# A graph network's first edge stage: four gathers for every group, no columns copied on chip

### Which function is being tuned?

```python
h = jnp.maximum(_layernorm(x), 0.0)
# layer 1
msg_in = jnp.concatenate([x[src], x[dst], edge_attr], axis=-1)      # x is h here
hid = jax.nn.relu(msg_in @ msg_W1 + msg_b1)
messages = hid @ msg_W2 + msg_b2
aggregated = jax.ops.segment_sum(messages, dst, num_segments=x.shape[0])
# update, layer norm, residual; then layer 2:
z = jax.nn.leaky_relu(x_l[src] + x_r[dst], 0.2)
e = jnp.einsum('ehc,hc->eh', z, att)                               # softmax over each target's edges
out = jax.ops.segment_sum(alpha[:, :, None] * x_l[src], dst, num_segments=n)
```

### Which lines change?

`picked` now is false for every group. GpSimd issues four gathers for every group instead of three in every fourth. `placed`, `pick_columns` and `fetch_picked` return at once, so the copies into `lone`, the register loads of their places, the fetch of the ids and the conversion of the ids go. TensorE's product with `lone` goes, and the addition takes all 512 columns in every group. The second edge stage is not touched.

```diff
 def picked(k, g):
 
-    return g % V == V - 1 and U <= g < k.groups - 1
+    return False
```

### What did one profiled run look like?

One profiled execution on the slowest core, in us unless ns is written; L12 is line 12 of the kernel. 1 busy time (PEld: TensorE's weight loads), 2 busy tenths in 40 slices (PEclk: granted clock), 3 DMA queues, 4 the chain that ended last, 5 costly groups with the idle time before them and its releaser, 6 DMA issues.

```text
span 4767.9 us, 79829 instructions
## 1 busy us (share of the span) xinstructions
PE 3447.5 (72%) x20476; PEld 2697.9 (57%) x20476; DVE 2746.1 (58%) x15541; ACT 2403.2 (50%) x10534; POOL 2913.2 (61%) x3084
## 2 busy tenths in 40 slices
PE   4877877777777777777757777767767677766766
PEld 3666656666666666666635555555555555555554
DVE  3555555555555555555536656665655665666566
ACT  3555555555555555555534444444444444444444
POOL 5666666666666666666466666666666666666664
PEclk7677677777777777777877778778777877788778
DMA  5334334444344434444322222222222222222221
GB/s 154 113 113 114 113 113 113 116 113 115 113 114 113 115 113 113 114 115 112 86 76 72 73 70 74 72 71 71 73 71 72 72 73 72 72 72 73 72 72 46
DMA packets 346428, 441.47 MB, mean 93 GB/s; under 512 B 162341, under 2 KB 202755, under 8 KB 345967
## 3 DMA queue, kind: packets, MB, share of 16 engines
q1 hardware_dynamic: 248511, 237.34, 17.2%
q0 software_dynamic: 97056, 198.77, 16.0%
q10 hardware_dynamic: 400, 0.20, 0.0%
HBM read 415.94 MB, written 20.07 MB: 91 GB/s over the span
## 4 chain that ended last, share of the span: by engine, by line
PE 28%; DVE 25%; another core or an unknown queue 19%; issue 16%; ACT 9%; DVEq 2%; DMA 0%; ACTq 0%; SPq 0%; POOL 0%; POOLq 0%
DVE lone L905 8%; PE bank L2361 6%; PE bank L2369 6%; PE bank L2376 4%; DVE m_pre L1723 3%; PE bank L1623 3%; PE bank L2385 2%; DVE t_new L2498 2%; ACT t_a_row L2418 2%; ACT t_a_edge L2404 2%; DVEq L901 2%; ACT t_pen L2423 2%; DVE m_hot L1712 2%; DVE m_hot_t L1710 1%
## 5 line engine op out<-in xcount | busy, mean ns | idle before, releaser
L956 POOL DMA_INDIRECT t_ring<-tab_l,src_t x1564 | 1481.7, 947 | 893.5 <-issue 418.0
L944 POOL DMA_INDIRECT m_ring<-tab_a,src_t x1469 | 1407.1, 958 | 908.5 <-issue 372.6
L1623 PE MATMUL bank<-w,m_attr_t 128*128 128x128 f32 x3128 | 815.4, 387 | 125.9 <-issue 118.8
L2361 PE MATMUL bank<-t_a_edge,t_ring 128*128 128x128 f32 x3128 | 564.9, 338 | 453.0 <-DVE t_cd L2511 329.1
L1623 PEld LDWEIGHTS bank<-w,m_attr_t 128*128 128x128 f32 x3128 | 685.6, 268 | 208.7 <-issue 160.4
L1680 ACT ACTIVATE lone<-HT 128x4 uint8 x6080 | 656.4, 192 | 262.9 <-issue 260.0
L2361 PEld LDWEIGHTS bank<-t_a_edge,t_ring 128*128 128x128 f32 x3128 | 504.9, 245 | 501.0 <-DVE t_cd L2511 362.6
L2404 ACT ACTIVATE t_a_edge<-bank 128x512 f32<-128x512 f32 x391 | 231.0, 591 | 1078.1 <-remote 570.1
L905 DVE COPY lone<-HT 128x4 uint8 x6080 | 538.7, 197 | 326.3 <-issue 323.0
L2369 PE MATMUL bank<-t_zt,att_wn 128*128 128x512 f32 x782 | 571.6, 822 | 20.7 <-DVE t_zt L2517 12.9
L1723 DVE TENSOR_TENSOR m_pre<-bank,m_ring 128x512 f32<-128x512 f32 (+1 forms) x391 | 256.4, 656 | 542.5 <-remote 413.9
(11 more groups left out here) (260 smaller groups left out, 5956.6 us busy)
## 6 DMA issues: line engine op xcount, KB each, us to landing
m_ring<-in_edge_attr_dram SPq DMA_DIRECT2D x390, 256.0 KB
t_rows<-dst_rows SPq DMA_DIRECT2D x196, 256.0 KB
m_rows<-dst_rows SPq DMA_DIRECT2D x196, 192.0 KB
t_ring<-tab_l,src_t POOLq DMA_INDIRECT x1564
m_ring<-tab_a,src_t POOLq DMA_INDIRECT x1469
m_win<-tab_b SPq DMA_DIRECT2D x391, 24.0 KB
t_win<-tab_r SPq DMA_DIRECT2D x391, 24.0 KB
tab_b<-n_b SPq DMA_DIRECT2D x47, 96.0 KB
```

The source lines that it names most:

```text
L944: pool.indirect_dma_start(out=r.got[u][0:rows, j, :], out_offset=None, in_=k.tab_a, in_offset=bass.IndirectOffsetOnAxis(ap=k.src_t[0:rows, ...
L956: pool.indirect_dma_start(out=r.got[u][0:rows, j, :], out_offset=None, in_=k.tab_l, in_offset=bass.IndirectOffsetOnAxis(ap=k.src_t[0:rows, ...
L1623: pe.matmul(p_hid[q % 2][:, e], lhsT=attr_t[q % 2][:, e], rhs=k.w1[:, 2, :], start=True, stop=False)
L2361: pe.matmul(p_nd[q % 2][:, 0:P], lhsT=r.got[g % r.deep][:, j, :], rhs=a_edge[q % 2][:, j, :], start=(j == 0), stop=(j == J - 1))
```

### How long did it take before?

| | |
|---|---|
| Time, median of 3 runs | 4775.25 us (4772.14 to 4782.66) |
| The profiled execution's own time | 4769.66 us |
| Its span in the trace | 4767.9 us |
| Granted TensorE clock, mean | 0.766 |
| PE busy (TensorE matmuls) | 3447.5 us, 72% |
| DVE busy (VectorE) | 2746.1 us, 58% |
| ACT busy (ScalarE) | 2403.2 us, 50% |
| POOL busy (GpSimd) | 2913.2 us, 61% |
| HBM traffic over the span | 91 GB/s |

### What did the forecast say?

TensorE's work was taken to set the first edge stage's pace: 190 fewer matmuls save 87 us, 12 us is given back for the extra gathers' traffic, making 75 us less, 4700 us, range 4570 to 4835.

### What happened to the run time?

Run time went up by 1.4%.

The kernel after took 4838.57 us (median of 6 runs, 4834.91 to 4852.83) against 4776.04 us (4772.14 to 4782.66): a ratio of 1.0137, 95% interval 1.012 to 1.0153, so about 63 us slower by the medians and 65 us by the ratio. The prediction had said 4700 us, faster.

A forecast was written before the change was run, and what follows sets the result against it.

The forecast's parts named there:

- GpSimd runs seven groups ahead and absorbs an additional gather in its waits: First edge stage: four gathers need 5.03 us of a 5.90 us group; 12 us given back for the extra gathers' traffic.
- TensorE's work sets the time; less work, less time: First edge stage: group time follows TensorE's busy time times clock by 1.78; removing 190 matmuls saves 87 us.
- The real work of TensorE runs longer than its records: First stage: TensorE's semaphore frees VectorE's addition and a GpSimd gather together, 4.7 us after the last picked matmuls are shown.
- Most of the copies are hidden: First stage: most of the copies, about 2.2 us a group on VectorE with gaps, lie beneath TensorE's work.
- some more: First stage: possible further saving from earlier masks and additions where VectorE is late; no size given.
- the case that the copies set the pace: First stage: without copies, groups fall toward GpSimd's 5.03 us, up to 330 us less; no separate chance given.
- If the gathers pace the stage, +119 us, 4894 us: First stage: 95 gathers return to the path at 1.26 us each; strongest opposing case, slower given 0.26.

### Why was the prediction wrong?

**The cause of the 63 us.** The change swaps copies on VectorE and ScalarE for 95 indexed gathers on GpSimd, and the gathers cost more than the copies had. With the copies alone taken out, the kernel ran at 0.9837 of the time before, 78 us less. With the fourth gathers then put in as well it ran at 1.0126, 138 us more. Taking out TensorE's product after that moved it to 1.0137, 5 us and inside the intervals. -78 + 138 + 5 = +65 us, and 1.0137 x 4776 is 65 us more. With the gathers alone added to the kernel before, it was 94 us slower.

**"GpSimd runs seven groups ahead and absorbs an additional gather in its waits": this step failed.** It priced all 95 gathers at 12 us, for their traffic, an amount that no run shows; they measured 94 us with the copies in and 138 us without. The lead was read rightly. In the kernel after, between 40 and 1500 us, these are GpSimd's gathers and then VectorE's additions:

```profile
40.00:1500.00 1460.00, 915.17 (x962) 0.69 0.41 114
```

```profile
40.00:1500.00 1460.00, 160.31 (x233) 0.69 0.41 114
```

962 / 4 = 240.5 groups gathered, 233 added: 7.5 groups ahead, some 45 us. Nor is there a queue of late transfers: the last gather of the stage started at 2413.3 us, and the software queue then moved its bytes:

```profile
q0 software_dynamic: 39, 0.06, 13.0%
```

That is from 2413 to 2415 us; from 2418 to 2422 us no packet moved. So a gather's data is there long before its addition, and a gather costs 0.99 to 1.45 us all the same. A lead shows that an engine's results aren't awaited. It doesn't show that its work is free for the others. The price came to light when the number of gathers was varied.

**"TensorE's work sets the time; less work, less time": this step failed.** It had valued the product with the copied columns at 87 us, from TensorE's busy time times clock, which stood to the time of a group as 1 to 1.78 in both stages. Even by that rule the value was too high: 0.347 us is the duration of one matmul of the product, and neighbours overlap; their busy time is 36.7 us for 144, 0.255 us each, which makes 64 us. Measured, the product is worth nothing that can be told from zero: 1.0126 with and 1.0137 without it among four gathers, 0.9837 with and 0.9851 without it among three. The equal ratios of the two stages don't prove that TensorE is the limit; both stages have four gathers in a group or nearly four, which may be why they agree, but no run varied the second stage. With three gathers in every group TensorE did a group in 4.73 us at clock 0.81. And the clock, which I took as given, is not: the kernel with gathers added has TensorE's instructions of before and 0.69 in the first stage instead of 0.74. The 76% busy of before (1290.83 of 1700 us) was no ceiling either: with three gathers in every group it was 82% (1236.88 of 1500 us) at a higher clock. The Trainium skill, page "Perfetto Trace Analysis", section "Identifying the Most-Contended Engine", says that matmul busy share isn't a good measure of how close TensorE is to its limit; the trace agrees.

**"The real work of TensorE runs longer than its records": open.** What waits for TensorE may see it late. In the kernel after, the last matmul of the hidden layer (line 1628) is shown at 1046.93 us and nothing more of TensorE until 1051 us, while VectorE and ScalarE wait:

```profile
1046.93 0.22 PE L1628 MATMUL bank<-m_win,m_hot_t 96*128 96x128 bf16 x1
...
1047.84 0.94 POOL L944 DMA_INDIRECT m_ring<-tab_a,src_t  x1 [0.30 <-issue]
1049.83 0.28 ACT L1668 ACTIVATE m_part<-bank 128x129 f32<-128x129 f32 x1 [2.94 <-remote]
1050.68 0.22 DVE L1736 TENSOR_TENSOR acc<-acc,bank 128x64 f32 x1 [4.46 <-remote]
```

But from "it is seen late" I concluded "it is full", and that does not follow. Both waits are "remote", so the trace names nobody who ended them, and no run here shows where the 3 us went. The Trainium skill, page "Perfetto Trace Analysis", section "Summary: the profiler window per engine type", says that the shown end of a TensorE instruction is an estimate and that the time a semaphore takes to spread is hidden; the trace can't put these waits to TensorE's own work.

**"Most of the copies are hidden": wrong in size.** I gave their removal no amount, only "some more" than the 87 us. It measured 78 us with three gathers in every fourth group, and (1.0196 - 1.0126) x 4776 = 33 us with four throughout. In the kernel before, between 400 and 2100 us, the copies kept VectorE busy for 407.1 us and idle ahead of them for 251.6 us, (407.1 + 251.6) / 288 = 2.3 us a group; 0.196 us is how long one of them takes, and neighbours overlap. Of the 2.3 us, 78 / 380 = 0.21 us in each of the 380 groups with copies reached the end. So most is hidden indeed, but the small part that isn't was worth as much as the prediction's whole gain. For the case that the copies set the pace, the prediction let a group fall from 5.90 us to GpSimd's 5.03 us and gave up to 330 us; (5.90 - 5.03) x 391 is 340 us.

**"If the gathers pace the stage, +119 us, 4894 us": right in the cause, not in the reason.** Its price of 1.26 us a gather lay within the 0.99 to 1.45 us measured. But it took that price as GpSimd's busy time and gap on the path, and GpSimd busy for 1.47 us with something else at the same place cost 0.39 us, so that the sizes agree is in part luck. It also lacked the gain of the copies; with that it would have come to +119 - 78 = +41 us, or +119 - 33 = +86 us. Slower got a chance of 0.26 because GpSimd was idle more than a fifth of the stage and far ahead.

**What stays open** is how an indexed gather slows engines that don't wait for it. Against being its bytes: SyncE moving as many, from consecutive rows, cost nothing measurable (0.2 us at most). Against being GpSimd's time, or the wait ahead of the gather: clearing a tile for 1.47 us behind the same wait cost 0.39 us. Against being just any transfer that GpSimd issues: a plain one of 128 rows of 512 B behind the same wait cost 0.14 us, with intervals that overlap. These three come from other chips than the kernel that they are compared with, but 0.39 us is far from 1.45 us, which would be 138 us in all. Nor do the other engines' instructions grow much: the longest addition of VectorE is 693 ns before and after, and only the waits grow. Removing the waits that space the gathers of a group made the kernel 119 us slower by the ratio to before, of which some 33 us lie in the unchanged second stage, and the first stage 55 us longer in the profile, on another chip. Which resource the indexed gather and the other engines share, no run here shows, nor whether the lower clock carries a part of the slowdown or only follows it. A transfer of scattered rows by another path than GpSimd was not tried. Smaller gathers, which would tell whether the price goes by rows, were not tried.

### What carries over to other kernels?

An engine that runs far ahead and still idles can set the pace through what its instructions do to the others; before its work is priced at zero, add or remove some of it and measure. Here each indexed gather is worth 1.0 to 1.45 us although nobody waits for its data, so replacing gathers pays as long as the replacement costs less than that: the copies cost 33 to 78 us and saved 94 to 138 us. And a ratio of busy time to time that agrees in two stages is a hint to test, as both stages may share the true cause.

### What did the runs show of the hardware that was not expected?

- An indexed gather of 128 rows of 512 B from GpSimd costs the kernel 0.99 to 1.45 us although it is issued some 45 us ahead of its use; a plain transfer from GpSimd of as many bytes costs 0.14 us, one from SyncE nothing measurable.
- Spacing helps: with the waits between a group's gathers the kernel took 1.0137 of the time before, without them 1.0386 on another chip, where 33 us of the difference lie in the unchanged second stage.
- In the kernel before, between 1000 and 1600 us, VectorE has 50 "remote" waits of over 1 us. None of them ends within a burst of gathers (less than 0.5 us apart), though bursts fill 76% of that stretch; 36 end 1.1 to 1.4 us after a burst's end. But of ScalarE's 24 such waits 15 end within a burst, and after the change 26 of VectorE's 79, with bursts filling 79%. GpSimd itself waits for some of the same events, so this is a pattern, not a cause shown.
- TensorE's granted clock in the first stage was broadly higher the faster the groups went, with the matmuls of a group nearly the same: 0.69 at 6.14 us a group (four gathers and the copies), 0.71 at 6.07 us (after), 0.74 at 5.90 us (before), 0.75 at 5.72 us (the copies alone taken out), 0.81 at 4.73 us (three gathers throughout). It is not the number of gathers alone: without the waits between them, four a group had 0.69 at 6.22 us.
